# Order of two VectorE steps in the attention loop of a graph kernel: raising the running maximum and rescaling the older chunk's sums

**Profiler page.** How to read it: one execution, slowest core, us unless ns; L and a number is a source line. 1 busy time by engine, 2 the same in 40 slices (tenths; PEclk the granted TensorE clock), 3 DMA queues, 4 the chain that set the end, 5 groups by cost and what they waited for, 6 DMA issues and landing times. The chain is left out here.

```text
span 4664.1 us, 100126 instructions
## 1 busy us (share of the span) xinstructions
PE 3896.4 (84%) x34767; PEld 3710.3 (80%) x34767; DVE 2836.8 (61%) x10341; ACT 1932.7 (41%) x5208; POOL 2442.7 (52%) x2495
## 2 busy tenths in 40 slices
PE   2999999999699996999946777777778877777776
PEld 2999999999599995999925777777777777777774
DVE  5788888888311113111165777777777777777776
ACT  3444444444200002000034666666665566666663
POOL 3200110110377743777405777777777777777770
PEclk7999999999899998999967888888887788888887
DMA  4333343333677755777513333333333333333322
GB/s 149 143 165 144 158 160 143 162 155 147 212 298 293 290 220 210 291 292 299 199 55 88 80 79 79 80 80 80 79 80 78 78 80 80 78 80 81 81 73 61
DMA packets 231351, 662.45 MB, mean 142 GB/s; under 512 B 73698, under 2 KB 170027, under 8 KB 214856
## 3 DMA queue, kind: packets, MB, share of 16 engines
q1 hardware_dynamic: 146728, 485.67, 27.7%
q0 software_dynamic: 80048, 169.85, 14.3%
q10 hardware_dynamic: 4080, 0.54, 0.1%
HBM read 482.38 MB, written 173.48 MB: 141 GB/s over the span
## 5 line engine op out<-in xcount | busy, mean ns | idle before, releaser
L625 POOL DMA_INDIRECT arena<-att_rows,idx_all x1612 | 1579.1, 980 | 567.6 <-issue 491.0
L683 PE MATMUL bank<-arena 128*128 128x128 f32 (+1 forms) x12250 | 1573.7, 280 | 12.1 <-issue 12.1
L683 PEld LDWEIGHTS bank<-arena 128*128 128x128 f32 x12250 | 1448.2, 193 | 12.6 <-issue 12.6
L625 POOL DMA_INDIRECT work<-h_rows,idx_all x752 | 712.5, 947 | 528.2 <-DMA h_rows<-arena 285.3
L1843 PE MATMUL bank<-work,arena 128*128 128x128 f32 x3224 | 562.2, 328 | 452.6 <-DVE mid L1660 307.5
L1843 PEld LDWEIGHTS bank<-work,arena 128*128 128x128 f32 x3224 | 471.7, 224 | 482.5 <-ACT work L1753 464.8
L1076 ACT COPY arena<-bank 128x392 f32<-128x392 f32 x782 | 381.2, 488 | 608.5 <-PE bank L992 606.5
L992 PE MATMUL bank<-work 128*128 128x100 bf16 x9375 | 530.8, 209 | 66.6 <-DVE work L820 42.3
L992 PEld LDWEIGHTS bank<-work 128*128 128x128 bf16 x9375 | 484.2, 98 | 90.7 <-DVE work L820 55.4
L820 DVE TENSOR_TENSOR work<-work,scratch 128x1600 bf16<-128x1600 bf16 x588 | 546.5, 984 | 0.0
L765 DVE TENSOR_TENSOR scratch<-scratch,bank 128x32 f32 x188 | 35.5, 189 | 755.4 <-PE bank L774 750.8
(11 more groups left out here) (230 smaller groups left out, 5599.3 us busy)
## 6 DMA issues: line engine op xcount, KB each, us to landing
arena<-adjacency SPq DMA_DIRECT2D x76, 3136.0 KB
adjacency<-arena SPq DMA_DIRECT2D x49, 3136.0 KB
scratch<-in_edge_attr SPq DMA_DIRECT2D x402, 128.0 KB
arena<-att_rows,idx_all POOLq DMA_INDIRECT x1612
work<-h_rows,idx_all POOLq DMA_INDIRECT x752
h_rows<-arena SPq DMA_DIRECT2D x24, 256.0 KB
att_rows<-work SPq DMA_DIRECT2D x25, 128.9 KB
work<-in_x SPq DMA_DIRECT2D x25, 125.0 KB
```

The lines of the kernel that those rows point to most:

```text
L625: pool.indirect_dma_start(out=out_rows[:, j, 0:width], out_offset=None, in_=table, in_offset=bass.IndirectOffsetOnAxis(ap=chunk_idx[:, j:j ...
L683: ins = nc.tensor.matmul(agg_bank[b % 2][:, 0:n], h_nodes[:, i, :], source[:, i, 0:n], start=(i == 0), stop=(i == last))
```

**Starting point.**

- time, median of 3 runs: 4702.7 us (4694.71 to 4721.55)
- the profiled execution's own time: 4665.8 us
- its span: 4664.1 us
- PE (TensorE matmul) busy: 3896.4 us, 84%
- DVE (VectorE) busy: 2836.8 us, 61%
- ACT (ScalarE) busy: 1932.7 us, 41%
- POOL (GpSimd) busy: 2442.7 us, 52%
- mean granted TensorE clock: 0.888 of full speed

**Task.**

```python
h = (node_features @ W_node.T).reshape(num_nodes, H, HD)
e = (edge_features @ W_edge.T).reshape(num_edges, H, HD)
att = jnp.sum(jnp.concatenate([h[src], h[tgt], e], axis=-1) * a, axis=-1)
att = jnp.where(att > 0, att, 0.2 * att)
m = jnp.maximum(segment_max(att, tgt), 0.0)
ex = jnp.exp(att - m[tgt])
denom = segment_sum(ex, tgt) + (num_edges - deg)[:, None] * jnp.exp(-m)
h_prime = segment_sum((ex / denom[tgt])[:, :, None] * h[src], tgt)
```

**Change tried.** VectorE's list of steps for one iteration has `raise_top` ahead of `scale_parts` in place of behind it. No instruction is added, removed or altered.

```diff
                             unrolled([
                                 (lambda c, u, t: compare_tops(c, u, base[c]), 4),
                                 (lambda c, u, t: negate(c, u), 3),
+                                (lambda c, u, t: raise_top(c, u, base[c]), 4),
                                 (lambda c, u, t: scale_parts(c, u, base[c]), 5),
-                                (lambda c, u, t: raise_top(c, u, base[c]), 4),
                                 (lambda c, u, t: merge(c, base[c]), 5),
```

**After the run.** The edit saved 1.1% of the run time.

The changed kernel takes 4651.73 us (median of 5 runs, 4649.82 to 4654.73) against 4702.7 us (5 runs, the three of the first table among them, 4682.34 to 4721.55): a ratio of 0.9893, with a 95% interval of 0.986 to 0.9925. It is faster by some 50 us, and its spread is 5 us where that of before is 39 us.

What follows compares the result with a forecast made beforehand. The prediction took GpSimd's gathers to bound the attention, so most of the loop's possible 134 us would become waiting for rows. Of 53 us of gather stretching it expected some 10 us back: 4692 us, range 4645 to 4715 us.

Steps and rivals of the forecast that it cites:

- a case that it gave 0.36: Whole kernel: faster than before by over 0.5%, chance 0.36.
- the gathers' stretching: GpSimd's attention gathers take 980 ns against 947 ns in the convolution layers: 33 ns over 1612, or 53 us.
- In the attention GpSimd sets the pace.: Attention: 1612 gathers of 980 ns plus 491.0 us of issue gaps, together 2070 us, 5.14 us per chunk, set the pace.
- 0.66 us for each of 203 waits, about 134 us that the loop could shed.: TensorE's weighted sums: ScalarE's copy ends at 3505.52, L1660 at 3506.18; the loop could shed about 134 us if nothing else bound.
- The gathers do bind it, so most of it becomes waiting for landing rows.: Attention loop: most of the about 134 us shed turns into VectorE's waiting for gathered rows.
- 33 ns over 1612, or 53 us, ... I expect little of it, some 10 us.: Attention gathers: up to 53 us could show if other engines' timing causes the stretching; some 10 us expected.
- The way to the slower side: VectorE's merge behind the rescaling: 0.18 us in 403 iterations adds 73 us, 4776 us; slower by over 0.5%, chance 0.11.

**Why the prediction's direction and range held and its reason did not.**

The prediction forecast 4692 us, 10 us of gain, and held it likeliest (0.53) that the time would stay within 0.5%. The kernel became 51 us faster, about 1%, a case that it gave 0.36. That the direction came out is owed to the mechanism it named, the earlier release of TensorE's weighted sums; that 4652 us lies in the range of 4645 to 4715 us is largely luck, for of what it let show in the time only the gathers' stretching, all 53 us of it, reaches that far down (4702.7 - 53 = 4650 us), and 13 us of it went.

- **"In the attention GpSimd sets the pace."** This is the step that failed. It is true after the change, not before. With the old order and a quarter of the gathers left out, the kernel still took 4673 us against 4693 us with all of them, and GpSimd stood idle 655.5 us for free slots. The loop of TensorE, ScalarE and VectorE was the limit, with the gathers close beside it. The sign was on the page: the profiled execution, 4665.8 us, lay below the lowest timed one, so a trace in which GpSimd never waits for a slot was read as the rule. In a second profile, of an execution of 4697.6 us, it waited 22.7 us, and the loop ended 32 us behind the last gather where it ends 11 us behind after the change.
- **The main cause** is that VectorE releases TensorE's weighted sums earlier, because the instruction that raises the maximum no longer stands behind the older chunk's rescaling (six instructions in the timeline, where the prediction counted four). TensorE's waits for that instruction fell from 293.2 to 1.5 us in 2000 us of trace. Taken ahead alone, with ScalarE's factors left as late as before, that instruction gave a ratio of 0.9884, against 0.9893 for the whole change; with the new order kept but the sums held back to the end of the rescaling, the ratio was 0.9966. Some 15 us were left in that last run, and what holds them stays open.
- **"0.66 us for each of 203 waits, about 134 us that the loop could shed."** The mechanism was right, the size a third of the measured one. With three gathers for each chunk the new order was 414 us quicker than the old (4672.96 to 4258.8 us). The sum took TensorE's work behind the wait as fixed, but the granted clock differed too: in two successive iterations of the first trace of before, 26 matmul instructions behind a wait of 0.75 us took 3.23 us at a granted clock of 1.00, and the 26 behind a wait of 1.50 us took 4.76 us at 0.64. Together the longer wait and the slower matmuls are 2.3 us for two chunks, near the 1.03 us for each chunk that the runs with three gathers gave. With the new order and three gathers the clock stood at 0.98 from 2500 to 4150 us; in the changed kernel, held back by the gathers, it stood at 0.82.
- **"The gathers do bind it, so most of it becomes waiting for landing rows."** Right for the kernel after: VectorE's waits for rows rose from 32.4 to 399.8 us, and the gathers run without a gap of their own making for 2057 us. That is why only some 50 us of 414 show.
- **"33 ns over 1612, or 53 us, ... I expect little of it, some 10 us."** The total of 4692 us rested on this term, and it came out near its size: the gathers fell from 980 to 972 ns, 13 us of busy time. Its condition, that the stretching comes from the other engines' timing, fits the runs: a gather took 944 ns with the old order and three gathers for each chunk, 982 ns with the sums held back and 969 ns with the raising of the maximum alone taken ahead. What was missing is the loop's own share, which the first trace hid.
- **The way to the slower side**, a merge that waits right behind the rescaling whose result it needs, at an estimated 0.18 us for each iteration, didn't show in the time. The wait itself is there: in the new order's timeline the merge began 0.23 us after the rescaling's last instruction had begun (3505.37 and 3505.60 us), where in the old order the next instruction began 0.11 us after it (3505.72 and 3505.83 us). With 399.8 us of waiting for rows VectorE has that time to spare.

**What to carry to other kernels.**

In an in-order engine, the step that releases another engine belongs ahead of the step that nobody waits for: look for a wait that ends with an instruction behind unrelated work, and move that instruction alone. Where two limits lie within a per cent of each other, a single profile can show either, so compare its own time with the timed runs before naming the limit. To learn which one binds, take away a part of one of them: a quarter of the gathers less was worth 20 us in the old order and some 393 us in the new one (4651.73 to 4258.8 us).

**What the runs showed of the hardware.**

**The granted clock changes from one iteration of the loop to the next.** In the first trace of before, four iterations of TensorE's work (windows view: busy us of PE, PEld, DVE, ACT, POOL, then granted clock, DMA share, GB/s):

```profile
3501.60:3504.90 3.30, 3.23 (x26) 3.05 (x26) 1.83 (x7) 2.44 (x8) 2.69 (x3) 1.00 0.31 83
3506.30:3511.10 4.80, 4.76 (x26) 4.56 (x26) 3.66 (x21) 1.77 (x4) 3.58 (x5) 0.64 0.37 80
3542.78:3549.41 6.63, 5.89 (x26) 5.66 (x26) 3.88 (x19) 3.18 (x10) 5.11 (x6) 0.50 0.29 71
3586.07:3590.18 4.11, 3.20 (x27) 3.06 (x27) 3.64 (x20) 2.67 (x8) 3.02 (x4) 1.00 0.34 81
```

The first ran at the full 2.4 GHz behind a wait of 0.75 us, the second partly at 1.2 GHz behind a wait of 1.50 us for the raised maximum; these two alternate through most of the trace. The wait so went with its own 0.75 us more and 1.5 us of slower matmuls, in every second iteration. With the new order and three gathers nearly every wait was 0.75 us, and the clock stood at 0.98. But the length of that wait does not decide the clock alone. The third iteration lies behind a wait of 0.75 us and ran wholly at 1.2 GHz, and the fourth lies behind a wait of 1.43 us and ran at 2.4 GHz; in the changed kernel the sums wait 0.75 us in nearly every iteration too, and its clock was 0.82 from 2500 to 4500 us. What else decides it stays open: no run here changed the wait alone.

**VectorE and GpSimd hold each other up.** In the timeline of after, one of the two small VectorE instructions that make the differences for ScalarE's factors (L1658) takes 0.41 us and ends at 3509.86, as the gather that began at 3508.91 ends (3509.85); on average that instruction takes 249 ns after the change and 192 ns before. The other way round, a gather is longer when it starts in the middle of VectorE's masking of the scores (L1611). The timeline with the new order and three gathers for each chunk:

```profile
3503.88 0.67 DVE L1611 TENSOR_TENSOR work<-scratch,z 128x512 f32<-128x512 f32 x1
...
3504.16 1.22 POOL L625 DMA_INDIRECT arena<-att_rows,idx_all  x1 [0.30 <-PE bank L1843]
...
3505.68 0.94 POOL L625 DMA_INDIRECT arena<-att_rows,idx_all  x1 [0.30 <-issue]
```

The masking ends 0.39 us after the first gather starts, and that gather takes 0.28 us longer than the next. In the first trace of before, the 106 gathers that started with about 0.3 us of masking left took 1.12 us on average, the 36 with about 0.4 us left 1.22 us, and the 20 with about 0.5 us left 1.33 us. The Trainium skill, page "SBUF — State Buffer", section "SBUF: two separate sides", says that the two engines share a pair of ports as an exclusive lock: whichever starts first, a GpSimd instruction or a VectorE instruction that runs in a 2-port mode or, against a GpSimd instruction that reads SBUF, has two SBUF inputs, holds the pair to its end, and the other is blocked. The traces fit this in both directions, by the 0.41 us and the 1.22 us above; whether L1658 runs in a 2-port mode no row here shows, and no run took the overlap away.
